# A graph network on one core: the update of a message layer split, and its quarters run alternately with the next tables

**Profile.** How to read it: one execution, slowest core, us unless ns; L and a number is a source line. 1 busy time by engine, 2 the same in 40 slices (tenths; PEclk the granted TensorE clock), 3 DMA queues, 4 the chain that set the end, 5 groups by cost and what they waited for, 6 DMA issues and landing times.

```text
span 7232.1 us, 115007 instructions
## 1 busy us (share of the span) xinstructions
PE 5550.4 (77%) x33009; PEld 4626.9 (64%) x33009; DVE 4562.2 (63%) x15055; ACT 2517.9 (35%) x9622; POOL 4647.0 (64%) x4865
## 2 busy tenths in 40 slices
PE   7998852888888777778867877767787776887775
PEld 6655522777776477777547776656666665776674
DVE  5434222666665477777546777765777774777775
ACT  2554312777774377777410111110111111111111
POOL 1777776777772277777217777736777753777770
PEclk9999999999996599999758999978999996999986
DMA  3111112444442255555214555534455543545441
GB/s 103 43 39 38 35 22 85 127 127 127 127 127 46 57 145 145 144 145 145 47 46 131 139 136 136 138 70 115 136 138 137 136 103 85 139 133 139 138 130 25
DMA packets 395823, 763.37 MB, mean 106 GB/s; under 512 B 110504, under 2 KB 254749, under 8 KB 394441
## 3 DMA queue, kind: packets, MB, share of 16 engines
q0 software_dynamic: 180928, 315.57, 20.8%
q1 hardware_dynamic: 209930, 426.15, 17.9%
q10 hardware_dynamic: 4352, 14.30, 0.7%
HBM read 648.79 MB, written 106.03 MB: 104 GB/s over the span
## 4 chain that ended last, share of the span: by engine, by line
POOL 42%; PE 21%; issue 16%; DVE 10%; DMA 8%; DVEq 1%; ACT 1%; ACTq 0%; POOLq 0%; SPq 0%
POOL AR L547 21%; POOL AR L539 16%; POOL rec_d L524 5%; PE PS L994 4%; DMA AR<-gtab_d,AR 3%; DMA AR<-ptab_d,AR 3%; PE PS L1184 3%; PE PS L1200 2%; DVE AR L1785 2%; DVE AR L1801 1%; PE PS L1197 1%; PE PS L1132 1%; PE PS L979 1%; PE PS L1115 1%; PE PS L1002 1%
## 5 line engine op out<-in xcount | busy, mean ns | idle before, releaser
L547 POOL DMA_INDIRECT AR<-gtab_d,AR x2436 | 2304.6, 946 | 1262.5 <-issue 708.4
L539 POOL DMA_INDIRECT AR<-ptab_d,AR x1624 | 1544.5, 951 | 768.4 <-issue 474.9
L1200 PE MATMUL PS<-AR,ident 128*128 128x140 f32 x4872 | 1197.3, 331 | 555.9 <-DMA AR<-gtab_d,AR 545.2
L1200 PEld LDWEIGHTS PS<-AR,ident 128*128 128x128 f32 x4872 | 846.7, 213 | 750.4 <-DMA AR<-gtab_d,AR 742.0
L1197 PE MATMUL PS<-AR 128*128 x4872 | 1101.8, 311 | 50.0 <-issue 49.2
L1785 DVE TENSOR_TENSOR AR<-AR,PS 112x132 f32 x2436 | 709.6, 291 | 568.7 <-DVE AR L1785 326.9
L1132 PE MATMUL PS<-AR,ident 128*128 128x160 f32 x3248 | 800.1, 329 | 346.0 <-DMA AR<-ptab_d,AR 341.4
L524 POOL DMA_INDIRECT rec_d<-AR x782 | 788.9, 1009 | 389.0 <-issue 234.6
L1197 PEld LDWEIGHTS PS<-AR 128*128 128x128 f32 x4872 | 854.3, 214 | 75.4 <-issue 74.2
L932 ACT ACTIVATE AR<-AR 128x448 f32<-128x448 bf16 x609 | 333.4, 571 | 1609.3 <-PE PS L1184 1608.9
L1184 PE MATMUL PS<-AR 128*112 128x132 f32 x4872 | 812.1, 313 | 81.0 <-DVE AR L1785 70.5
(11 more groups left out here) (320 smaller groups left out, 8086.7 us busy)
## 6 DMA issues: line engine op xcount, KB each, us to landing
AR<-ste_d SPq DMA_DIRECT2D x404, 512.0 KB
AR<-nbb_d SPq DMA_DIRECT2D x303, 224.0 KB, 3.4
ste_d<-AR SPq DMA_DIRECT2D x101, 512.0 KB
AR<-gtab_d,AR POOLq DMA_INDIRECT x2436
AR<-ptab_d,AR POOLq DMA_INDIRECT x1624
nbb_d<-AR SPq DMA_DIRECT2D x101, 224.0 KB, 2.4
AR<-key_d SPq DMA_DIRECT2D x94, 224.0 KB
rec_d<-AR POOLq DMA_INDIRECT x782, 2.1
```

The costliest lines, as they stand in the source:

```text
L539: e.indirect_dma_start(out=XJ1[:, t % 32, :], out_offset=None, in_=tabs_d[0][:, :], in_offset=off).then_inc(done_, 16)
L547: e.indirect_dma_start(out=xj2(t)[:, t % 4, :], out_offset=None, in_=tabs_d[1][:, :], in_offset=off).then_inc(done_, 16)
L1200: x = e.matmul(o, ident[:, :], xj2(t)[:, t % 4, :], start=False, stop=True, skip_group_check=True)
```

**Timings so far.**

| what | before |
| --- | --- |
| time, median of 3 runs | 7234.13 us (7229.87 to 7245.47) |
| the profiled execution: time, span | 7233.84 us, 7232.1 us |
| busy: TensorE, VectorE, ScalarE, GpSimd | 77%, 63%, 35%, 64% of the span |
| chain that ended last | GpSimd 42%, TensorE 21%, issue 16%, VectorE 10%, DMA 8% |
| 1800 to 2200 us (first message layer): busy TensorE, VectorE, ScalarE, GpSimd | 334, 276, 310, 303 of 400 us |
| 2260 to 2360 us (update): busy TensorE, GpSimd; granted clock | 97.6, 0 of 100 us; 0.50 |
| 2400 to 2460 us (tables): busy TensorE, GpSimd; granted clock | 60, 0 of 60 us; 0.50 |
| 3540 to 3700 us (second update, output): busy TensorE, GpSimd; granted clock | 131.3, 0 of 160 us; 0.50 |

**Task.**

```python
ecat = jnp.concatenate([h[src], h[dst]], axis=-1)
em = jax.nn.relu(_layernorm(ecat @ wm.T + bm, gm, bem)) * w[:, None]
msum = jax.ops.segment_sum(em, dst, num_segments=n)
cnt = jax.ops.segment_sum(jnp.ones_like(w), dst, num_segments=n)[:, None]
valid = (cnt > 0).astype(h.dtype)
messages = msum / (cnt + 1e-08) * valid
tw = jax.nn.sigmoid(h @ wg.T + bg)
h_new = jax.nn.relu(_layernorm(jnp.concatenate([h, messages], axis=-1) @ wu.T + bu, gu, beu))
return tw * h_new + (1 - tw) * h
...
out = h_t @ w_out.T + b_out
norm = jnp.linalg.norm(out, axis=-1, keepdims=True)
return out / jnp.maximum(norm, 1e-12)
```

**Change tried.** The node's own part of the update's product (H times its weights) is made during the message layer, one block at a time behind a pair's tiles: two transposes into unused columns of the pair's PSUM bank, two ScalarE copies, two products behind a scatter product, and a VectorE copy into Z. The message's shift (the count of a target's weights times the norm's bias) becomes a row of the update's weights, and the division by the degree goes into the VectorE eviction that adds the own part. Behind the layer, the quarters of the update alternate with the quarters of the next source table, or of the output product. The target's table gets a loop of its own, with transposes of its own, behind the source table. The message weights of the second layer are loaded and prepared during the first, and chunk masks are made every 5 quads of tiles and not every 7. The core of the diff, in the order ScalarE, TensorE, VectorE:

```diff
@@ -50,6 +50,10 @@
 
 
 ENDS, STEPS, PXR = rounds_of_attention()
+
+OWN = [{30 + 5 * b: b for b in range(NB)}, {136 + 2 * b: b for b in range(NB)}]
+
+BANK, PLACE = (0, 0, 0, 1, 1, 2, 2), (0, 1, 2, 0, 1, 0, 1)
 NCH = len(ENDS)
...
@@ -876,6 +909,13 @@
                             continue
 
                         w.wait_ge(s_sum, pair_at(l, u))
+                        b = OWN[l].get(j)
+                        if b is not None and u % 2 == 0:
+                            w.wait_ge(s_mm, mm_at(f"taq{l}", NB - 1))
+                            w.wait_ge(s_scat, pair_at(l, own_pair(l, b - 3)))
+                            e.activation(HT1[:, b % 3, :], PS[u % 4][:, 320:320 + B], ACT.Copy)
+                        elif b is not None:
+                            done(e.activation(HT2[0:32, b % 3, :], PS[u % 4][0:32, 320:320 + B], ACT.Copy), s_tsu)
                         if u >= 8:
                             w.wait_ge(s_vt, pair_at(l, u - 8))
                         for t in (2 * u, 2 * u + 1):
...
+                def sums_turned(b):
+                    w.wait_ge(s_tpu, sum_at(l, b))
+                    w.wait_ge(s_mmu, sum_at(l, b - 3))
+                    e.activation(MT1[:, b % 3, :], PS[b % 2][:, 0:B], ACT.Copy)
+                    done(e.activation(MT2[:, b % 3, :], PS[b % 2][0:33, 128:128 + B], ACT.Copy), s_tsu)
...
+                def products_out(q, ks):
+                    p, n = ("tab1", D) if l == 0 else ("out", 128)
+                    w.wait_ge(s_mm, mm_at(p, q * CH + ks[-1]))
+                    for k in ks:
+                        done(e.activation(Z[:, q * CH + k, 0:n], PS[(2, 2, 2, 5)[q] + BANK[k]][0:B, PLACE[k] * n:(PLACE[k] + 1) * n], ACT.Copy), s_aev)
+
+                def products(q, norm_of=None, roots_of=None):
+                    for k in range(CH):
+                        b = q * CH + k
+                        turn_block("tab1" if l == 0 else "out", b, b % 2, HT1, HT2, True)
+                        if k == 4:
+                            products_out(q, (0, 1, 2))
+                            if roots_of is not None:
+                                roots(roots_of)
+                        if l == 1 and norm_of is not None:
+                            if k == 2:
+                                norm_root(norm_of)
+                            if k == 5:
+                                row_root(norm_of)
+                    products_out(q, (3, 4))
+                    products_out(q, (5, 6))
+
+                updated(0)
+                updated(1, roots_of=0)
+                products(0, roots_of=1)
+                updated(2, norm_of=0)
+                products(1, roots_of=2)
+                updated(3, norm_of=1)
+                products(2, roots_of=3)
+                products(3, norm_of=2)
...
+                for p, c0 in ((f"tab{l}", 0), (f"taq{l}", D))[l:]:
+
+                    for b in range(-1, NB):
+                        if b + 1 < NB:
+                            w.wait_ge(s_dve, DV["henc"] if l == 0 else DV["h0_3"])
+                            turn_block(p, b + 1, H, (b + 1) % 2, True)
+                        if b < 0:
+                            continue
+                        o = PS[2 + b % 4][0:B, 0:D]
+                        w.wait_ge(s_ts, tp_at(p, b))
+                        w.wait_ge(s_dve, DV[f"w{l}"])
+                        if p == "tab0":
+                            w.wait_ge(s_aev, aev_at(p, b - 4))
+                        else:
+                            w.wait_ge(s_aev, aev_at(f"tab{l}", NB - 1))
+                            w.wait_ge(s_dev, dev_at(p, b - 4))
+                        e.matmul(o, HT1[:, b % 3, :], WPQ1[:, c0:c0 + D], start=True, stop=False)
+                        done(e.matmul(o, HT2[:, b % 3, :], WPQ2[:, c0:c0 + D], start=False, stop=True), s_mm)
+
+                w.wait_ge(s_dve, DV[f"wf{l}"])
+                w.wait_ge(s_dev, dev_at(f"taq{l}", NB - 1))
+                e.matmul(PS[2][0:33, 0:D], BEC1, WU1v[:, 1, 0:D], start=True, stop=False)
+                done(e.matmul(PS[2][0:33, 0:D], BEC2, WU2v[0:32, 1, 0:D], start=False, stop=True), s_pe)
+                w.wait_ge(s_dve, DV[f"wu{l}"])
...
@@ -1114,6 +1202,13 @@
                             for t in (2 * v_, 2 * v_ + 1):
                                 x = e.matmul(PS[4 + v_ % 2][0:B, (t % 2) * 161:(t % 2 + 1) * 161], SW[:, (t // 4) % 4, t % 4, :],
                                              VB[:, v_ % 6, t % 2, :], start=True, stop=True, skip_group_check=True)
+                            b = OWN[l].get(v_ // 2 - 1) if v_ % 2 == 0 else None
+                            if b is not None:
+
+                                o = PS[4][0:B, 322:483]
+                                w.wait_ge(s_tsu, own_at(l, b))
+                                e.matmul(o, HT1[:, b % 3, :], WU1v[:, 0, :], start=True, stop=False, skip_group_check=True)
+                                x = e.matmul(o, HT2[:, b % 3, :], WU2v[:, 0, :], start=False, stop=True, skip_group_check=True)
                             done(x, s_scat)
                         if 0 <= u < 2 * NQ:
                             if l == 0:
...
+                            b = OWN[l].get(j)
+                            if b is not None:
+                                f0, f1 = (0, 128) if u % 2 == 0 else (128, D)
+                                x = e.transpose(PS[u % 4][0:f1 - f0, 320:320 + B], H[:, b, f0:f1], ident[0:B, 0:B])
                             done(x, s_sum)
...
+                def sums_turned(b):
+                    w.wait_ge(s_tsu, upd_at(l, b - 2))
+                    e.transpose(PS[b % 2][:, 0:B], ACC1[:, b, 0:128], ident[0:B, 0:B])
+                    done(e.transpose(PS[b % 2][0:33, 128:128 + B], ACC1[:, b, 128:161], ident[0:B, 0:B]), s_tpu)
+
+                def updated(q, bank):
+                    for k in range(-1, CH):
+                        b = q * CH + k
+                        if k + 1 < CH:
+                            sums_turned(b + 1)
+                        if k < 0:
+                            continue
+                        o = PS[bank + BANK[k]][0:B, PLACE[k] * 161:(PLACE[k] + 1) * 161]
+                        w.wait_ge(s_tsu, upd_at(l, b))
+                        e.matmul(o, MT1[:, b % 3, :], WU1v[:, 1, :], start=True, stop=False, skip_group_check=True)
+                        done(e.matmul(o, MT2[:, b % 3, :], WU2v[:, 1, :], start=False, stop=True, skip_group_check=True), s_mmu)
+
+                def products(q, bank):
+                    p, n = ("tab1", D) if l == 0 else ("out", 128)
+                    w.wait_ge(s_dve, DV[f"h{l}_{q}"])
+                    for k in range(-1, CH):
+                        b = q * CH + k
+                        if k + 1 < CH:
+                            turn_block(p, b + 1, H, (b + 1) % 2, True)
+                        if k < 0:
+                            continue
+                        o = PS[bank + BANK[k]][0:B, PLACE[k] * n:(PLACE[k] + 1) * n]
+                        w.wait_ge(s_ts, tp_at(p, b))
+                        if l == 0:
+                            w.wait_ge(s_dve, DV["w1"])
+                        else:
+                            w.wait_ge(s_w[5], 48)
+                        e.matmul(o, HT1[:, b % 3, :], WPQ1[:, 0:n], start=True, stop=False, skip_group_check=True)
+                        done(e.matmul(o, HT2[:, b % 3, :], WPQ2[:, 0:n], start=False, stop=True, skip_group_check=True), s_mm)
+
+
+                p = "tab1" if l == 0 else "out"
+                w.wait_ge(s_acc, pair_at(l, 2 * NQ - 1))
+                w.wait_ge(s_rms, pair_at(l, 2 * NQ - 1))
+                if l == 0:
+                    w.wait_ge(s_ste_ev, NQ)
+                else:
+                    w.wait_ge(s_mk, NCH)
+                updated(0, 2)
+                updated(1, 5)
+                w.wait_ge(s_dve, DV[f"us{l}_0"])
+                products(0, 2)
+                w.wait_ge(s_dve, DV[f"us{l}_1"])
+                updated(2, 5)
+                w.wait_ge(s_aev, aev_at(p, CH - 1))
+                products(1, 2)
+                w.wait_ge(s_dve, DV[f"us{l}_2"])
+                updated(3, 5)
+                w.wait_ge(s_aev, aev_at(p, 2 * CH - 1))
+                products(2, 2)
+                w.wait_ge(s_dve, DV[f"us{l}_3"])
+                products(3, 5)
             for l in range(3):
                 p = f"gat{l}"
...
+            def update(l, q):
+
+                lo = q * CH
+                Uz, Hc, tc = U[:, lo:lo + CH, 0:D], H[:, lo:lo + CH, :], tw33[:, lo:lo + CH]
+                w.wait_own()
+                for ks in ((0, 1, 2), (3, 4), (5, 6)):
+                    w.wait_ge(s_mmu, sum_at(l, lo + ks[-1]))
+                    for k in ks:
+                        b = lo + k
+                        v(e.scalar_tensor_tensor(U[:, b, :], PS[(2, 5, 5, 5)[q] + BANK[k]][0:B, PLACE[k] * 161:(PLACE[k] + 1) * 161],
```

(194 more changed lines are left out.)

125 lines of the change are left out of this document (45 added, 80 removed), and 5 rows, old and new, of the table DV.

**Outcome.** The kernel now needs 2.3% less time.

| | before | after |
| --- | --- | --- |
| time, median of 4 runs (us) | 7232.48 (7229.87 to 7245.47) | 7070.61 (7064.69 to 7076.22) |
| ratio to before, 95% interval | | 0.9773 (0.9756 to 0.979) |
| the profiled execution's span (us) | 7232.1 | 7069.1 |
| busy: TensorE, VectorE, ScalarE, GpSimd (us) | 5550.4, 4562.2, 2517.9, 4647.0 | 5523.2, 4561.9, 2511.6, 4643.2 |

What follows compares the result with a forecast made beforehand. The prediction took GpSimd's gathers to set the pace of a message layer, with time to win between layers, when no gather runs. It summed 7234 - 91 (104 saved, 13 charged) - 67 + 5 = 7081 us, range 7030 to 7140.

Steps and rivals of the forecast that it cites:

- The four terms of the forecast: Both pauses, stall and collisions: 104 us saved less 13 us stall, 67 us saved, 5 us added for collisions.
- 104 us saved in the first pause: Between the message layers: update and both tables took 219 us; 115 us should remain before the store.
- 13 us of stall: Start of the second message layer: charged because the ring of 32 gathers fills before TensorE finishes the destination table.
- 67 us saved in the second pause: Before the first attention layer: TensorE's 108 us and VectorE's 112 us alternate, estimated 145 us in place of 212.
- 5 us of collisions: Inside the layers: 5 us added to the forecast time for collisions.
- the gathers set the pace of a message layer: Message layers: each lasts as long as 812 gathers; 56 added blocks should fit in TensorE's 341 us of waits.
- eight quarters of 13.5 us on TensorE: First pause: four quarters of update and four of source table, 108 us, left before the store.
- some 7 us of waiting for VectorE: First pause: wait for VectorE's first quarter, about ten passes of 1.33 us.
- The price of a block, 1.9 us: TensorE at half clock: two transposes of 427 ns and two 161-wide products of 541 ns.
- the forecast's 48 us for the rest: Pause before the first attention layer: some 48 of its 260 us, for last pairs and attention tables, stay.
- The way to slower: Inside the layers: added products delay the gathers' ring 4 us per block, 224 us back, about 7300 us; slower 0.03.

**Why the prediction was right.**

The kernel was forecast at 7081 us in a range of 7030 to 7140 and took 7070.61, 2.27% below before. The main cause: the gathers stand still between the layers while TensorE, at half clock, does the update and the next tables; the change takes work out of these pauses. The largest part is the nodes' own part of the update's product, 28 blocks of two transposes and two products per layer: put back behind the layer alone, it lengthened the two pauses by 55.3 and 56.7 us and the kernel by 115 of the 162 us won.

The four terms of the forecast missed by 10 us at most, and in part against each other: 104 us saved in the first pause (measured 100.9), 13 us of stall (the second layer became 15.6 longer), 67 us saved in the second pause (76.9), 5 us of collisions (none seen).

- That the gathers set the pace of a message layer and the added work fits into TensorE's waits: right. From its first to its last gather the first layer took 1017.6 us before and 1016.6 after (1016.7 with the own product put back behind the layers), while TensorE was busy 848.3 and then 866.3 of 1020 us in it (the trace's stretch from 1210 to 2230 us). The work that costs 55 us in a pause at a granted clock of 0.50 adds 18 us of busy time at 0.98 inside the layer, and none of it to the layer's length; with that work back behind the layers TensorE's busy time in the first layer was 847.4 us again (1199.7 to 2219.7 us there). Over both layers TensorE's wait for gathers was 302.0 us without the added work and 263.3 with it.
- That the pause between the message layers shrinks by 104 us, counted as eight quarters of 13.5 us on TensorE and some 7 us of waiting for VectorE: measured 100.9 (248.1 to 147.2) with one wait of 5.2 us. The sum was right because TensorE's work is the limit: it was busy for 131.2 of 146 us there. The price of a block, 1.9 us, came out in part by luck. The forecast added two transposes at 427 ns and two products at 541; but each product leaves two records in the trace, 56 for 28 blocks, and all of them overlap. In the update after, 1.91 us pass from one block to the next, of which the two transposes take 0.43 us and the two products 1.48. So the transposes were priced too high and the products too low, by about as much. The parts of the saving, which the forecast had not told apart: 55 us of own product; about 30 us because the old table's block, 320 columns for both tables at once, took 2.97 us (its starts at 2391.62 and 2394.59 us in the chain of waits) and a block of 160 columns takes 1.90 (VectorE's copies of the target table start at 2373.29 and 2375.19 us), 28 x 1.07; and 19.2 us for which TensorE had waited for the second layer's message weights. These make 104 us, of which new waits take a few back, 5.2 us for VectorE's first quarter the longest. The 19.2 us were read in the trace only, no run put them back.
- That the target's table, now a loop of its own beside the first gathers, costs a stall of 13 us because the ring of 32 fills: measured 16.4. With the store held back until that table was made, the pause was 54.0 us longer, the stall was gone, and the kernel was 35 us slower. Against the kernel before, the split wins less, by these numbers an estimated 30 - 16 = 14 us, since both loops transpose every block.
- That the pause before the attention layers shrinks by 67 us: measured 76.9 (260.2 to 183.3). This is the term that was mis-sized. It was put at 145 us of TensorE and VectorE waiting on each other; with the forecast's 48 us for the rest, 135 were measured. TensorE waited only 5.9 us there for VectorE's quarters. The own product, 28 blocks or 53 us of TensorE at 1.91 us each, lengthened the pause by 56.7 us when it was put back; so TensorE's work sets this pause too, and VectorE's mostly hides beside it. Of the 76.9 us the own product makes 56.7. The rest matches waits for blocks that ScalarE copies out after a transpose: 30.5 us for the output product and 2.4 for the update before, 3.2 and 7.1 after. That the moved roots on ScalarE are what removed these was not tried by itself.
- That collisions inside the layers cost 5 us: nothing of it shows.
- The way to slower, products in TensorE's order that hold up the ring of gathers by 4 us a block: it did not happen. GpSimd's single gaps inside the layers stayed at 0.3 us but for the start of the second layer.
- The alternation of update and table quarters, which the forecast used only in its estimate for the second pause: it is worth nothing. With all updates first and all products behind them the ratio to before was 0.9769 (0.9751 to 0.9788) in place of 0.9773, and the pauses were 140.3 and 185.4 us in place of 147.2 and 183.3. VectorE's quarter of an update, eight passes of 1.33 us and seven short ones of 2.1 us together, takes about as long as TensorE's quarter, seven blocks of 1.91 us; that either order keeps TensorE fed for this reason is argued, not shown.

Left open: what the folded shift and degree are worth alone. They take VectorE's three passes a quarter ahead of the update away, of which TensorE had to wait only for the first quarter's, 5.5 us a layer.

**What to carry to other kernels.**

Find the stretches in which the engine that sets the pace stands still, and read there which engine is busy: here, work taken out of such a pause was won in full, and the same work put beside the pacing engine cost nothing, since it fitted in waits. Before reordering stages so that two engines overlap, compare what each needs for one step: where the one that limits is already fed, another order moves nothing. And when work is moved behind the start of a buffered producer, the buffer's depth in time (here 32 gathers of 1.25 us, 40 us) is what it hides; the rest is a stall.

**What the runs showed of the hardware.**

TensorE stayed at its lower clock through the whole pause although it was busy nearly all the time. From 2260 to 2360 us it was busy 97.6 of 100 us before and 91.6 after, at a granted clock of 0.50 (1.2 GHz) in both. Before, the clock had fallen while the last pairs of the layer ran out: 1.00 from 2200 to 2220 us with 16.3 of 20 us busy, then 0.83 and 0.68 in the next two stretches of 20 us with 14.3 and 12.9 busy. The stretch after (length, then busy us and instructions of TensorE's products, its weight loads, VectorE, ScalarE and GpSimd, granted clock, DMA share, GB/s):

```profile
2260.00:2360.00 100.00, 91.58 (x277) 53.58 (x277) 56.40 (x70) 32.65 (x128) 0.00 (x0) 0.50 0.00 1
```

With all updates ahead of all products it was busy 97.12 of the same 100 us and the clock was 0.50 as well. The Trainium skill, "TensorE: Matmul & The Clock Gate", Part 1, says that the throttled state is the default and that activity releases it. Here, by these records, products and transposes back to back in float32 did not release it for over 100 us, while the message layer before them, also in float32 and busy 866.3 of 1020 us, ran at 0.98. Why is not shown. The two states that the same section of the Trainium skill lists, 1.2 and 2.4 GHz, are the two levels seen. The lower clock makes the work in the pause dearer: a record of a product of 161 columns with 128 rows took 487 ns on average in it, one with 33 rows 533, and the scatter's records of the same 161 columns and 128 rows 310 ns over the layers, 1.6 times less:

```profile
L1203 PE MATMUL PS<-AR 128*112 128x161 f32 x3248 | 605.3, 310 | 47.1 <-DVE AR L1792 42.6
```
